# A deformable convolution: the last five taps are weighed and turned by TensorE with diagonal matrices

**Profiler page.** How to read it: one execution, slowest core, us unless ns; L and a number is a source line. 1 busy time by engine, 2 the same in 40 slices (tenths; PEclk the granted TensorE clock), 3 DMA queues, 4 the chain that set the end, 5 groups by cost and what they waited for, 6 DMA issues and landing times.

```text
span 345.0 us, 4916 instructions; the slowest of 8 cores (339.3 to 345.0 us)
## 1 busy us (share of the span) xinstructions
PE 260.4 (75%) x1521; PEld 212.6 (62%) x1521; DVE 271.9 (79%) x580; ACT 188.6 (55%) x473; POOL 182.0 (53%) x183
## 2 busy tenths in 40 slices
PE   2969999999999999999999998951212741318465
PEld 1557988999898998889998875341111321104344
DVE  0679999899998999999998567779995665746864
ACT  1458799877898768868887552020222242222353
POOL 4353257432475322334343023787878787778770
PEclk9999999999999999999999999975555785556988
DMA  7384010000100001000000054656555556555561
GB/s 191 120 245 157 2 36 0 0 3 2 36 0 2 0 3 35 2 0 2 1 3 0 2 198 149 179 152 191 159 167 166 174 156 200 164 172 167 167 211 55
DMA packets 10193, 31.64 MB, mean 92 GB/s; under 512 B 1735, under 2 KB 2680, under 8 KB 10168
## 3 DMA queue, kind: packets, MB, share of 16 engines
q0 software_dynamic: 6480, 21.24, 21.0%
q1 hardware_dynamic: 3688, 10.10, 9.7%
HBM read 27.02 MB, written 3.13 MB: 87 GB/s over the span
## 4 chain that ended last, share of the span: by engine, by line
PE 45%; POOL 25%; DVE 10%; issue 10%; ACT 5%; DMA 4%; POOLq 0%; SPq 0%; DVEq 0%; ACTq 0%
POOL patch L1243 25%; PE ps L532 15%; PE ps L473 9%; PE ps L465 9%; DVE e_lo L980 2%; PE ps L402 2%; DMA x_own<-in_x 2%; PE ps L415 2%; PE ps L590 2%; DVE nmax L962 2%; PE ps L417 1%; PE ps L416 1%; ACT e_sb L760 1%; PE ps L445 1%; DMA patch<-patch_table,idx 1%
## 5 line engine op out<-in xcount | busy, mean ns | idle before, releaser
L1243 POOL DMA_INDIRECT patch<-patch_table,idx x81 | 100.2, 1237 | 33.6 <-issue 24.4
L1198 POOL TENSOR_SCALAR a_sb<-e_sb,rden 128x640 f32<-128x640 f32 x72 | 57.7, 802 | 93.4 <-DVE rden L970 93.3
L772 ACT ACTIVATE e_hi<-ps 128x256 fp32r<-128x256 f32 (+1 forms) x144 | 60.3, 437 | 24.9 <-PE ps L473 21.4
L980 DVE TENSOR_TENSOR e_lo<-ps,e_hi 128x256 fp32r<-128x256 f32 (+1 forms) x144 | 65.7, 481 | 6.4 <-ACT e_hi L772 4.5
L640 PE MATMUL ps<-w,samp 128*128 128x128 f32 x81 | 21.7, 393 | 61.5 <-DVE samp L1165 60.4
L473 PE MATMUL ps<-w,a_sb 128*128 128x128 f32 x360 | 67.3, 273 | 0.5 <-DVE e_lo L980 0.4
L1152 DVE TENSOR_TENSOR patch<-patch,wts 128x512 f32<-128x512 f32 (+2 forms) x29 | 39.2, 1352 | 26.4 <-DMA patch<-patch_table,idx 26.2
L640 PEld LDWEIGHTS ps<-w,samp 128*128 128x128 f32 x81 | 13.1, 193 | 71.0 <-DVE samp L1165 67.5
L760 ACT ACTIVATE e_sb<-ps,nmax 128x576 f32<-128x576 f32 x72 | 53.1, 738 | 5.7 <-DVE nmax L962 5.5
L843 ACT ACTIVATE patch<-patch,wts 128x128 f32<-128x128 f32 x64 | 20.4, 390 | 65.4 <-DMA patch<-patch_table,idx 65.4
L465 PE MATMUL ps<-phi,theta 128*128 128x288 f32 x288 | 52.9, 306 | 3.3 <-DMA phi<-phi 2.2
(11 more groups left out here) (101 smaller groups left out, 372.6 us busy)
## 6 DMA issues: line engine op xcount, KB each, us to landing
x_rest<-in_x SPq DMA_DIRECT2D x6, 576.0 KB, 8.5
patch<-patch_table,idx POOLq DMA_INDIRECT x81, 3.7
phi<-phi SPq DMA_DIRECT2D x4, 288.0 KB, 3.0
patch_table<-stage SPq DMA_DIRECT2D x3, 384.0 KB, 2.5
patch_table<-stage SPq DMA_DIRECT2D x2, 512.0 KB, 2.7
x_own<-in_x SPq DMA_DIRECT2D x1, 576.0 KB, 7.5
wd<-in_w_conv SPq DMA_DIRECT2D x1, 576.0 KB, 9.7
x_own<-in_x SPq DMA_DIRECT2D x1, 384.0 KB, 6.0
```

Source lines behind the costliest of these rows:

```text
L772: act.activation(e_hi[:, u % 2, k0:k1, span], ps[:, turned_bank(n, part), 0:(k1 - k0) * CH].rearrange("p (k n) -> p k n", n=CH), ACT.Copy) ...
L980: dve.tensor_tensor(e_lo[:, u % 2, k0:k1, span], ps[:, turned_bank(n, part), 0:(k1 - k0) * CH].rearrange("p (k n) -> p k n", n=CH), e_hi[: ...
L1198: pool.tensor_scalar(a_sb[:, n % 4, :].rearrange("p (h m) -> p h m", h=2), with_twin(e_sb[:, n % 4, :]), rden[:, n % 4:n % 4 + 1], 0.0, AL ...
L1243: pool.indirect_dma_start(patch[:, n % NCH, k].rearrange("p j o -> p (j o)"), None, patches, bass.IndirectOffsetOnAxis(ap=idx[:, n * KK + ...
```

**Starting point.**

| what | value |
|---|---|
| time, median of 3 runs | 347.8 us (347.73 to 348.72) |
| time of the profiled execution | 346.83 us |
| its span, slowest core (core 6) | 345.0 us (339.3 to 345.0 on the cores) |
| TensorE matmul busy | 260.4 us (75%), 1521 instructions |
| VectorE busy | 271.9 us (79%), 580 instructions |
| ScalarE busy | 188.6 us (55%) |
| GpSimd busy | 182.0 us (53%) |
| chain that ended last, by engine | PE 45%, POOL 25%, DVE 10%, issue 10%, ACT 5%, DMA 4% |

**Computes.**

```python
def gather(iy, ix):                                   # a pixel of the image, zero outside
    ...
v = (wy0 * wx0)[:, None] * gather(iy0, ix0)
v = v + (wy0 * wx1)[:, None] * gather(iy0, ix0 + 1)
v = v + (wy1 * wx0)[:, None] * gather(iy0 + 1, ix0)
v = v + (wy1 * wx1)[:, None] * gather(iy0 + 1, ix0 + 1)
...
x = _L0_conv_ref(x, ...)                              # non-local attention, batch norm, residual
om = _conv3x3(x, w_off, b_off)                        # 9 offsets (y, x) and 9 masks a pixel
...
cols = _bilinear_gather(x, py, px) * mask[:, None]    # 9 taps a pixel, each of 4 weighed corners
out = jnp.einsum('bckhw,ock->bohw', cols, w.reshape(O, C, KK))
out = out + b[None, :, None, None]
...                                                   # batch norm with running statistics
return jax.nn.relu(out)
```

**Patch.** For groups 2, 3 and 4 of the last chunk (taps 4 to 8) neither VectorE nor ScalarE weighs or adds. VectorE builds, for each of their 20 corners, a 128 x 128 matrix with the corner's weights of the 128 pixels on the diagonal; it does so in three instructions (8, 8 and 4 matrices) ahead of its work on the first group of the last chunk. TensorE multiplies each corner's `patch` by its diagonal matrix and accumulates the four corners in PSUM, which gives the weighed sum already turned. ScalarE's copy and the convolution stay as they were.

```diff
--- before.py
+++ after.py
@@ -84,6 +84,9 @@
 LAST_GROUPS = ((0, 2), (2, 4), (4, 6), (6, 8), (8, KK))
 TAP_GROUPS = [(n, i, k0, k1) for n in range(CHUNKS)
               for i, (k0, k1) in enumerate(GROUPS if n < CHUNKS - 1 else LAST_GROUPS)]
+
+DIAG_FROM = 2
+DIAG_GROUPS = LAST_GROUPS[DIAG_FROM:]
 
 OUT_PARTS = [(u, 0, NCH) for u in range(OWN - 1)] + [(OWN - 1, 0, NCH - 1), (OWN - 1, NCH - 1, NCH)]
 
@@ -163,6 +166,7 @@
         patch = sb("patch", [CH, NCH, KK, 4, C])
         samp = sb("samp", [CH, NCH, KK, C])
         sides = sb("sides", [CH, NCH, KK, 2, C])
+        diag = sb("diag", [CH, KK - DIAG_GROUPS[0][0], 4, C])
         cols = sb("cols", [C, 2, KK, UN])
         stage = sb("stage", [CH, TT, 2, C])
         wts = sb("wts", [CH, TAPS * 4])
@@ -250,6 +254,7 @@
         landed = [[sem(f"landed{c}_{g}") for g in range(len(LAST_GROUPS))] for c in range(NCH)]
         scaled = sem("scaled")
         corner_step = sem("corner_step")
+        diag_ready = sem("diag_ready")
         samp_done = sem("samp_done")
         cols_done = sem("cols_done")
         cols_ready = sem("cols_ready")
@@ -326,8 +331,14 @@
             return landed[n % NCH][i], 16 * sum(k1 - k0 for m, j, k0, k1 in TAP_GROUPS
                                                 if j == i and m <= n and m % NCH == n % NCH)
 
+        def by_diagonals(j):
+
+            return TAP_GROUPS[j][0] == CHUNKS - 1 and TAP_GROUPS[j][1] >= DIAG_FROM
+
         def shared_taps(j):
 
+            if by_diagonals(j):
+                return 0
             n, _, k0, k1 = TAP_GROUPS[j]
             return 1 if n >= 2 and k1 - k0 > 1 else 0
 
@@ -641,6 +652,22 @@
                                       samp[:, n % NCH, k, :], ident)
                 tr.then_inc(cols_done, 1)
 
+            def weigh_corners(j):
+
+                n, i, k0, k1 = TAP_GROUPS[j]
+                pe.wait_ge(diag_ready, i - DIAG_FROM + 1)
+                if col_bank(n, i) in OUT_BANK:
+                    pe.wait_ge(out_ready, OUT_BANK.index(col_bank(n, i)) + 1)
+                else:
+                    pe.wait_ge(cols_ready, group_at(n - 1, COL_BANK.index(col_bank(n, i))) + 1)
+                pe.wait_ge(*landed_of(n, i))
+                for k in range(k0, k1):
+                    for corner in range(4):
+                        mm = pe.matmul(ps[:, col_bank(n, i), (k - k0) * CH:(k - k0 + 1) * CH],
+                                       patch[:, n % NCH, k, corner, :], diag[:, k - DIAG_GROUPS[0][0], corner, :],
+                                       start=(corner == 0), stop=(corner == 3))
+                mm.then_inc(cols_done, 1)
+
             def out_conv(u, c0, c1, k0=0, k1=KK):
 
                 alone = (u, c0) == OUT_PARTS[-1][0:2]
@@ -673,7 +700,10 @@
             pe.wait_ge(msk_ready, 2)
             for j, (n, i, k0, k1) in enumerate(TAP_GROUPS):
                 u, c = divmod(n, NCH)
-                turn_samples(j)
+                if by_diagonals(j):
+                    weigh_corners(j)
+                else:
+                    turn_samples(j)
                 if j == 1:
                     for h in range(2, len(SETS)):
                         turn_offsets(h)
@@ -1165,6 +1195,16 @@
                 dve.tensor_tensor(samp[:, b, k0:k1, :], sides[:, b, k0:k1, 0, :], sides[:, b, k0:k1, 1, :], ALU.add)\
                     .then_inc(samp_done, 1)
 
+            def spread_weights(k0, k1):
+
+                t0, k = (CHUNKS - 1) * KK, DIAG_GROUPS[0][0]
+                shape = [CH, 4 * (k1 - k0), C]
+                dve.wait_ge(wts_ready, set_of(CHUNKS - 1) + 1)
+                dve.tensor_tensor(diag[:, k0 - k:k1 - k].rearrange("p k j o -> p (k j) o"),
+                                  ident.unsqueeze(1).to_broadcast(shape),
+                                  wts[:, 4 * (t0 + k0):4 * (t0 + k1)].unsqueeze(2).to_broadcast(shape), ALU.mult)\
+                    .then_inc(diag_ready, 1)
+
             dve.wait_ge(w1_loaded, 16 * 3)
             for i in range(2):
                 index(i)
@@ -1185,7 +1225,11 @@
                 if (n, i) == (2, 0):
                     for h in range(2, len(SETS)):
                         weights(h)
-                add_corners(j)
+                if (n, i) == (CHUNKS - 1, 0):
+                    for part in DIAG_GROUPS:
+                        spread_weights(*part)
+                if not by_diagonals(j):
+                    add_corners(j)
 
         @block.gpsimd
         def _(pool):
```

**Effect.** Change in run time: +0.83%.

The changed kernel takes 350.24 us (median of 9 executions, 349.69 to 366.38) where the kernel before takes 347.63 us (345.53 to 348.72) beside it. The ratio is 1.0083 with a 95% interval of 1.0052 to 1.0115: slower by 2.9 us (1.8 to 4.0). The ratios here leave out disturbed executions; medians and highest times do not.

The account below looks back on a forecast made before the run. The last chunk was taken as bound by a chain from each landing through VectorE and ScalarE to TensorE, then by TensorE. 1.6 us at full clock plus 0.5 us for low clock gave 2.1 us more: 349.9 us, within 348.5 to 351.7.

Parts of the forecast that it names:

- TensorE's chain: Last chunk, from the second group's transposition: 72 records at 0.12 us, 8.6 us without a pause, from 335.6 to 344.2.
- the low clock: Last chunk's tail: part of TensorE's work runs at the 1.2 GHz level after an emptier stretch, adding 0.5 us.
- the records at full clock: Tail on TensorE: work lasts until 344.2 where the last activation started at 342.63, 1.6 us more at full clock.
- The bound moves from the landings to TensorE: Tail of the last chunk: TensorE becomes the bound, with all landings in by then; 1.6 us more at full clock.
- the scaling and the adding behind a pair's product: Taps 4 to 8, removed work: after a product of 0.69 us, about as much for scaling and adding.
- VectorE's 3 us of spreading: Ahead of the last chunk's first group: 3.1 us on VectorE, making the second group ready 1.5 us late.
- The rival way: Tail: TensorE keeps up, spreading's delay is absorbed, last activation at about 341.4, 346.6 us; faster by over 0.3%: chance 0.08.

Follow-up runs that it names:

- spreading alone: The changed kernel with the diagonal matrices built but read by nothing, all taps going the old way; 348.79 us, ratio 1.0031 (0.9977 to 1.0085) to the kernel before.

**Why the prediction was right.**

The forecast was 349.9 us with a range of 348.5 to 351.7, slower with a chance of 0.80. Measured are 350.24 us against 347.63, a ratio of 1.0083 (1.0052 to 1.0115).

**The main cause.** TensorE carries the tail of the changed kernel. The 20 products show as 40 records, and together with the convolution that was there before they queue up behind the second transposition of the last chunk. From there to the last activation the kernel before took 7.49 us (median of the eight cores) and the changed one takes 10.23 us, without a pause on TensorE until its last wait for a copy. With the products left out and everything else kept the same part took 7.64 us. The whole tail, from the end of VectorE's work for the chunk before, grew from 13.30 to 16.93 us. Of these 3.6 us, 0.9 come from the later start of TensorE's chain (the second transposition comes 6.70 us after the end of that work instead of 5.83), 1.7 from the low clock (10.23 against 8.54 us with TensorE kept busy), and 1.05 remain for the records at full clock (8.54 against 7.49).

**TensorE's chain, forecast as 72 records at 0.12 us, 8.6 us without a pause.** Right: with TensorE's idle time filled and so the clock at full, the part from the second transposition to the last activation took 8.54 us on seven of eight cores and 8.49 on the eighth.

**The bound moves from the landings to TensorE.** Right. All the work taken from VectorE and ScalarE lay in parallel to this queue: on the slowest core VectorE is done at 334.6 us and TensorE works on for 11 us more. The forecast put the scaling and the adding behind a pair's product at about 0.69 us together; in the kernel before VectorE waited 0.67 us for ScalarE's scaling there and then added for 0.69. The misreading didn't enter the sum, since that work was off the path. With one tap in place of five on the new way (8 records) the queue isn't there and the ratio to the kernel before is 0.997 (0.9938 to 1.0002).

**VectorE's 3 us of spreading, forecast to delay the second group by 1.5 us.** The three instructions took 2.96 us. The delay was over-sized: the second transposition of the last chunk came 6.70 us after the end of VectorE's work for the chunk before, 1.2 us later than on the slowest core of the kernel before (5.46) and 0.9 us later than on its median core. With the spreading kept and the products left out the tail grew by 1.1 us, so this step is real but the smaller one. These 1.1 us also hold a delay of the gathers' issues, which the queue on TensorE hides in the changed kernel.

**The low clock, forecast as 0.5 us.** This is the term that was mis-sized: it is 1.7 us (median), and 2.7 us on the slowest core, which took 11.28 us where 8.54 are possible. The forecast took the low level seen from 334 to 337 us in the kernel before, held that a later start would leave TensorE idle for longer, and counted only part of the work at that level. The idle time did grow, but the low level hardly did: in the part from the second transposition to the last activation it stood for 3.4 us before and 3.6 us after (medians of the cores). What changed is its price. Where TensorE has no pauses, about half of the low time is lost, 1.7 us of 3.6; where it waits anyway, none was seen to be. On the slowest core TensorE stood idle for 3.8 us ahead of the first transposition, the clock fell to the 1.2 GHz level around 334 us, and 26 records were worked off at it, 16 of them in 3.47 us where the next 16 took 1.95. The level comes at a different moment on each core: two of the eight did the first 16 diagonal records in 1.95 us. Filling the idle time with products that nobody reads shortened that part from 10.23 to 8.54 us; the ratio to the kernel before went from 1.0083 to 1.0034 (0.9995 to 1.0073), whose interval overlaps with the changed kernel's. A filling of 20 such records, which with the blocks built early gave 8.54 us too (median), gave the kernel before nothing that can be measured (0.9981, 0.9953 to 1.0008), and its tail was no shorter (13.73 us against 13.30), because it waited for landings and VectorE and not for TensorE. The Trainium skill, TensorE: Matmul & The Clock Gate, section "What's actually happening", says that the default state of the clock is the throttled one and that activity releases it; the runs agree: behind the second transposition the clock was 1.00 throughout on all eight cores once the idle time was filled, and 0.50 for 1.4 to 5.8 us without.

The forecast sum was 2.1 us. Measured are 2.9 us in the time (1.8 to 4.0) and 3.6 us in the tail of the median core: 0.6 us less for the late start, 1.2 us more for the clock, and 0.95 us more for the records at full clock, since the forecast measured them against the slowest core of the kernel before, whose part behind the second transposition took 8.49 us, and not against the median of 7.49. The time is that of the slowest core of each execution; the mean of those spans grew by 2.7 us (345.80 to 348.53, in separate sets of executions), the mean of all cores by 3.3. That the forecast of 349.9 us came within 0.4 us of the time is therefore partly luck: the over-sized delay made up for some of the two terms that were too small, and the slowest core's time grew by less than the tail.

**The rival way, TensorE keeps up and the end comes at 346.6 us.** It did not happen: the chain from the second transposition on had no idle time in which the added records could have been absorbed.

**What to carry to other kernels.**

When work is moved to an engine to shorten a chain, count the records that then stand in that engine's own order between the last landing and the end, and price them at the clock that the trace shows in that stretch, not at the best one. An engine whose low clock costs nothing as long as it waits for others pays for it as soon as it becomes the bound: here with half of the time that the low level lasted. Moving preparatory work "to where VectorE waits" isn't free when GpSimd is issuing gathers beside it: look at what the neighbour's instructions do in that stretch first.

**What the runs showed of the hardware that was not expected.**

A gather of GpSimd whose issue begins while a VectorE `tensor_tensor` with both operands in SBUF is running ends about 0.82 us after that instruction does, for instructions of 0.7 to 2.3 us. Two pairs from the timeline of core 4 of the changed kernel:

```profile
317.53 1.76 DVE L1182 TENSOR_TENSOR patch<-patch,wts 128x1536 f32<-128x1536 f32 x1 [3.26 <-DMA patch<-patch_table,idx]
...
318.28 1.82 POOL L1287 DMA_INDIRECT patch<-patch_table,idx  x1 [0.30 <-issue]
...
322.63 1.76 DVE L1182 TENSOR_TENSOR patch<-patch,wts 128x1536 f32<-128x1536 f32 x1 [1.25 <-DMA patch<-patch_table,idx]
323.02 2.19 POOL L1287 DMA_INDIRECT patch<-patch_table,idx  x1 [0.30 <-issue]
```

VectorE ends at 319.29 and 324.39, the gathers at 320.10 and 325.21: 0.81 and 0.82 us later. The gather that stands beside the end of the spreading (issued at 330.19 for 1.43 us, VectorE's blocks done at 330.81) ends at 331.62, again 0.81 later. Over the eight cores of the kernel before, 344 gathers began beside such an instruction of at least 0.6 us, and 338 of them ended 0.80 to 0.84 us after it; the 115 that met no VectorE instruction took 0.95 us.

The six others had begun at most 0.03 us after the VectorE instruction. They took 0.94 to 0.95 us, as if alone, and the VectorE instruction took up to 0.07 us longer (1.79 to 1.83 us for one that else takes 1.76). One of them, on core 6 of the kernel before:

```profile
318.19 1.81 DVE L1152 TENSOR_TENSOR patch<-patch,wts 128x1536 f32<-128x1536 f32 x1 [2.75 <-DMA patch<-patch_table,idx]
318.21 0.95 POOL L1243 DMA_INDIRECT patch<-patch_table,idx  x1 [0.30 <-issue]
```

In all eight kernels profiled every gather that began up to 0.03 us after such an instruction, but for one in the changed kernel, went ahead, and every one that began 0.05 to 0.15 us after it waited. So in these traces the order of the two starts decides which of them waits.

With the spreading in the last chunk the nine gathers' issues there took 11.6 us (changed kernel) and 12.1 us (spreading alone, medians of the cores) against 10.4 in the kernel before. In the changed kernel this delay of the landings is hidden behind TensorE's backlog; with the spreading alone it shows in the tail, and with the blocks built early in the length of the chunks that have them.

The Trainium skill, SBUF — State Buffer, section "Who interferes with whom", says that a VectorE instruction with two SBUF inputs contends with a GpSimd instruction that reads SBUF. The gathers read their indices from SBUF, and the trace agrees with that sentence. The same section says that `tensor_tensor` was not seen to stall DMA, and infers that it takes only the read side of the shared ports while the making of descriptors needs the write side; here the measurement differs, with 1.09 us for the issue of a gather beside VectorE (median) against 0.95 alone and up to 3.06 us, and the measurement decides. Which of the gather's steps waits no run here shows.
